# A cross-attention block: fixed operand rows by another queue, start loads in another order, and the last iteration's output work on VectorE

**Trace summary.** One profiled execution on the slowest core, in us unless ns is written; L12 is line 12 of the kernel. 1 busy time (PEld: TensorE's weight loads), 2 busy tenths in 40 slices (PEclk: granted clock), 3 DMA queues, 4 the chain that ended last, 5 costly groups with the idle time before them and its releaser, 6 DMA issues.

```text
span 437.9 us, 9780 instructions
## 1 busy us (share of the span) xinstructions
PE 379.1 (87%) x3804; PEld 207.2 (47%) x3804; DVE 315.1 (72%) x624; ACT 254.9 (58%) x350; POOL 213.0 (49%) x175
## 2 busy tenths in 40 slices
PE   7859679999999989999999999998999987878730
PEld 5425334564446545554455454654455444444310
DVE  2137746566888688886898688868888699886526
ACT  2123236666656776676666765677667664667631
POOL 6452541707452675447571785167545754153260
PEclk9979969999999999999999999999999998999885
DMA  6585462521343053603452144304350220010002
GB/s 195 102 241 137 137 196 73 191 81 53 120 145 125 7 167 132 190 3 115 139 182 60 52 167 150 122 5 171 138 180 4 75 99 30 4 49 4 1 17 79
DMA packets 28877, 45.33 MB, mean 104 GB/s; under 512 B 4256, under 2 KB 11040, under 8 KB 28832
## 3 DMA queue, kind: packets, MB, share of 16 engines
q1 hardware_dynamic: 26512, 39.47, 28.8%
q0 software_dynamic: 1008, 3.67, 2.4%
q10 hardware_dynamic: 1312, 1.58, 1.4%
HBM read 13.76 MB, written 4.19 MB: 41 GB/s over the span
## 4 chain that ended last, share of the span: by engine, by line
PE 61%; ACT 13%; SPq 9%; issue 6%; DVE 5%; DMA 2%; POOL 2%; ACTq 0%; POOLq 0%; DVEq 0%
PE ps_o L880 15%; PE ps_side L788 11%; PE ps_t L849 10%; ACT probs L512 10%; PE ps_s L827 8%; PE ps_side L781 6%; SPq L280 5%; PE ps_s L857 3%; PE ps_side L805 3%; SPq L267 3%; PE ps_t L857 3%; ACT oT L519 2%; DVE block_max L649 2%; DMA stack_K<-parts_k 1%; PE ps_side L797 1%
## 5 line engine op out<-in xcount | busy, mean ns | idle before, releaser
L649 DVE TENSOR_REDUCE block_max<-ps_s 128x8 f32<-128x1024 f32 x160 | 193.8, 1220 | 63.5 <-PE ps_s L857 62.7
L512 ACT ACTIVATE probs<-ps_t 128x1024 f32<-128x1024 f32 x150 | 153.4, 1022 | 77.4 <-PE ps_t L857 76.7
L880 PE MATMUL ps_o<-probs,v_op 128*32 128x512 f32 (+3 forms) x1024 | 90.5, 448 | 4.9 <-ACT probs L512 4.9
L827 PE MATMUL ps_s<-stack_K,stack_Q 53*128 53x384 f32 (+3 forms) x512 | 81.1, 376 | 9.8 <-DMA stack_Q<-parts_q 5.1
L849 PE MATMUL ps_t<-stack_Q,stack_K 55*128 55x384 f32 (+2 forms) x480 | 70.0, 349 | 19.6 <-ACT probs L512 14.2
L827 PEld LDWEIGHTS ps_s<-stack_K,stack_Q 53*128 53x128 f32 x512 | 41.6, 189 | 67.9 <-issue 42.0
L459 POOL TENSOR_TENSOR acc<-acc,base 128x256 f32<-128x256 f32 x32 | 23.3, 728 | 74.9 <-DVE acc L692 73.8
L849 PEld LDWEIGHTS ps_t<-stack_Q,stack_K 55*128 55x128 f32 x480 | 39.6, 189 | 38.1 <-ACT probs L512 31.3
L418 POOL TENSOR_TENSOR parts_k<-proj_k,parts_k 128x512 fp32r<-128x512 f32 x14 | 17.8, 1270 | 61.8 <-ACT parts_k L537 61.8
L857 PE MATMUL ps_s<-triangle,select 64*128 64x128 bf16 (+1 forms) x680 | 46.0, 214 | 0.0
L857 PE MATMUL ps_t<-triangle,select 64*128 64x128 bf16 (+1 forms) x600 | 38.7, 208 | 0.0
(11 more groups left out here) (108 smaller groups left out, 489.8 us busy)
## 6 DMA issues: line engine op xcount, KB each, us to landing
stack_K<-parts_k SPq DMA_DIRECT2D x96, 128.0 KB, 2.8
stack_Q<-parts_q SPq DMA_DIRECT2D x90, 128.0 KB, 2.9
ctxT_sb<-in_ctxT SPq DMA_DIRECT2D x8, 512.0 KB, 3.5
x_sb<-in_x SPq DMA_DIRECT2D x8, 512.0 KB, 4.1
xT_sb<-in_xT SPq DMA_DIRECT2D x7, 512.0 KB, 3.6
out<-y POOLq DMA_DIRECT2D x7, 512.0 KB, 3.4
stack_Q<-parts_q ACTq DMA_DIRECT2D x6, 128.0 KB, 5.4
xT_sb<-in_xT ACTq DMA_DIRECT2D x1, 512.0 KB, 9.5
```

The lines of the kernel that those rows point to most:

```text
L512: nc.scalar.activation(probs[:, slot:slot + 2, :], t_banks(b, j)[:], ACT.Exp, scale=SCALE).then_inc(p_ready, 1)
L649: v.tensor_reduce(dst, ps_s[n % 2][:].rearrange("p b (c k) -> p (b c) k", k=P), AX.X, ALU.max)\
L827: mm(banks[:, s, c:c + w], q_s[rows, pair, tile * P:(tile + 1) * P], k_s[rows, pair, 0:w], start=(k == 0), stop=False, skip_group_check=True)
L880: last = mm(ps_o[r * VC:(r + 1) * VC, S - w:S], v_op[b % 2][:, tile, 4 * group + r, :], probs[:, slot, c:c + w], start=(tile == 0), stop=( ...
```

**Starting point.**

| what | value |
|---|---|
| time, median of 3 runs | 438.29 us (437.45 to 438.78) |
| the profiled execution, its time and its span | 439.7 us, 437.9 us |
| busy: PE, DVE, ACT, POOL | 379.1, 315.1, 254.9, 213.0 us |
| the chain that ended last, by engine | PE 61%, ACT 13%, SPq 9%, issue 6%, DVE 5% |
| of it, the two lines that issue stack strips and fixed rows from SyncE (L280, L267) | 5% and 3% of the span |
| SyncE issues the four fixed-row DMAs of the first buffer | first at 5.73 us |
| ScalarE scales output rows (L570) | 32 times, 590 ns each |
| ScalarE copies an output group (L519), the one at the end | 0.69 us at 420.16 us |

**Reference program.**

```python
Q = relu(x @ Wq + bq);  K = relu(ctx @ Wk + bk);  V = relu(ctx @ Wv + bv)   # 8 x 512 x 256
s = per-head Q @ K.T / sqrt(16)
s = NEG where the key row of ctx sums to 0, and where key > query           # causal
p = softmax(s), times 0 where the query row of x sums to 0
o = per-head p @ V, heads side by side, plus x
out = gamma * (o - mean) / (std + 1e-8) + beta                             # per row, std with n - 1
```

**Change tried.** The fixed rows are split by halves of the stack, with a semaphore for each half, and issued from GpSimd instead of SyncE: the first half of buffer 0 before GpSimd makes the identity and the triangles, the second half after them, and buffer 1 after `values(0)`. SyncE's start is now wk, ctx, x transposed; V's weights and bias go to ScalarE's queue behind wq and the small biases. The low part of the first Q half is computed by VectorE, and its two strips are issued by SyncE. In the last iteration VectorE copies the output groups, adds the last group's residual, and normalises and scales the rows of the batch before the last in other steps than before. GpSimd's gamma and beta for that batch come between residual 0 and residual 1. The last batch's rows have a buffer of their own, `y_last`.

```diff
+NORM_LAST = {0: (0,), 2: (1, 2), 3: (3, 4), 4: (5, 6)}
+Y_LAST = 5
...
-        def fix_rows(eng, i):
+        def fix_rows(eng, i, hf):
...
-                    eng.dma_start(stack[o][i][first:first + rows, :, :].bitcast(F32),
-                                  fixed[o][:].unsqueeze(1).to_broadcast([rows, PAIRS, S])).then_inc(fixed_in[i], 16)
+                    eng.dma_start(stack[o][i][first:first + rows, hf * 4:hf * 4 + 4, :].bitcast(F32),
+                                  fixed[o][:].unsqueeze(1).to_broadcast([rows, PAIRS // 2, S])).then_inc(fixed_in[i][hf], 16)
...
             load_ctx(0)
-            load("V", (wv_sb[:, :, 0:D], wvT.rearrange("(c p) n -> p c n", p=P)),
-                 (bv_sb[:, 0:D], bv.partition_broadcast(P)))
-            sp.wait_ge(fixed_ready, 2)
-            fix_rows(sp, 0)
+            load_xT(0)
             stack_half(sp, "K", 0, 0)
+            stack_half(sp, "Q", 0, 0, (1,))
             stack_mask(0, 0)
             stack_mask(0, 1)
...
             load_x(0)
-            fix_rows(sp, 1)
...
+            pool.wait_ge(fixed_ready, 2)
+            fix_rows(pool, 0, 0)
             g.affine_select(out=ident[:], in_=ident[:], compare_op=ALU.not_equal, fill=1.0, base=0,
...
             pool.wait_ge(const_ready, N_CONST_POOL + N_CONST_DVE)
-            steps.done(g.memset(v_op[0][:], 0.0))
+            fix_rows(pool, 0, 1)
...
-            low("Q", 0, 0)
             value_sum(0)
+            steps.done(g.memset(v_op[0][:], 0.0))
+            low("Q", 0, 1)
             values(0)
-            low("Q", 0, 1)
+            for hf in range(HALVES):
+                fix_rows(pool, 1, hf)
             steps.done(g.memset(v_op[1][:], 0.0))
-            for t in range(B + 1):
+            for t in range(B):
...
+            addend(B - 1)
+            residual(B - 1, 0)
+            leave(B - 2)
+            residual(B - 1, 1)
+            residual(B - 1, 2)
...
+            act.dma_start(w_sb["Q"][:], wqT.rearrange("(c p) n -> p c n", p=P)).then_inc(w_in["Q"], 16)
             act.dma_start(b_sb["K"][:], bk).then_inc(w_in["K"], 16)
             act.dma_start(b_sb["Q"][:], bq).then_inc(w_in["Q"], 16)
-            act.dma_start(w_sb["Q"][:], wqT.rearrange("(c p) n -> p c n", p=P)).then_inc(w_in["Q"], 16)
-            act.dma_start(xT_sb[:], xT[0].rearrange("(c p) s -> p c s", p=P)).then_inc(xT_in, 16)
+            act.dma_start(wv_sb[:, :, 0:D], wvT.rearrange("(c p) n -> p c n", p=P)).then_inc(w_in["V"], 16)
+            act.dma_start(bv_sb[:, 0:D], bv.partition_broadcast(P)).then_inc(w_in["V"], 16)
...
-            stack_half(act, "Q", 0, 0)
+            stack_half(act, "Q", 0, 0, (0,))
...
+                if n == B * GROUPS:
...
+                    v.tensor_tensor(acc[b % 2][:, :, cols], acc[b % 2][:, :, cols], base[:, :, cols], ALU.add)\
+                        .then_inc(resid_ready, 1)
+
+            def copy_output(b, i):
...
+                v.tensor_scalar(oT[i % 2][:], ps_o[:], least_denom[:], None, ALU.add).then_inc(o_copied, 1)
+
+            def scale_rows(b):
...
+                    v.tensor_scalar(y[:, q, :], acc[b % 2][:, q, :], rstd[:, q:q + 1], shift[:, q:q + 1],
+                                    ALU.mult, ALU.add).then_inc(y_ready, 1)
...
             low("K", 0, 0)
+            low("Q", 0, 0)
...
+                    if t == B:
+
+                        if (m - LAG) % GROUP_STEPS == 0:
+                            copy_output(B - 1, (m + STEPS - LAG) // GROUP_STEPS - 1)
+                        for step in NORM_LAST.get(m, ()):
+                            normalise(B - 2, step)
+                        if m == Y_LAST:
+                            scale_rows(B - 2)
```

More of the change, by code:

```diff
@@ L190, in xattn @@
         y = sb("y", [P, NT, D], F32)
+        y_last = sb("y_last", [P, NT, D], F32)
         ps_s = [ctx.enter_context(nc.psum_tensor(f"ps_s{i}", [P, 2, S], F32)) for i in range(2)]
@@ L202, in xattn @@
         fixed_ready = sem("fixed_ready")
-        fixed_in = [sem(f"fixed_in{i}") for i in range(2)]
+        fixed_in = [[sem(f"fixed_in{i}{hf}") for hf in range(HALVES)] for i in range(2)]
         ctx_in = sem("ctx_in")
@@ L266, in fix_rows, with stack_half @@
                     first = s * SUB + COARSE
-                    eng.dma_start(stack[o][i][first:first + rows, :, :].bitcast(F32),
-                                  fixed[o][:].unsqueeze(1).to_broadcast([rows, PAIRS, S])).then_inc(fixed_in[i], 16)
-        def stack_half(eng, o, b, hf):
+                    eng.dma_start(stack[o][i][first:first + rows, hf * 4:hf * 4 + 4, :].bitcast(F32),
+                                  fixed[o][:].unsqueeze(1).to_broadcast([rows, PAIRS // 2, S])).then_inc(fixed_in[i][hf], 16)
+        def stack_half(eng, o, b, hf, chosen=(0, 1)):
             if b >= 2:
@@ L274, in stack_half @@
             for r, part in sorted(enumerate(K_PART if o == "K" else Q_PART), key=lambda row: row[1]):
+                if part not in chosen:
+                    continue
                 if part == 1:
@@ L323, in stack_mask @@
                 else:
-                    sp.wait_ge(fixed_in[b], 4 * 16)
+                    sp.wait_ge(fixed_in[b][hf], 4 * 16)
                 for s in range(2):
@@ L372, in _ @@
                 sp.wait_ge(last_scaled, q + 1)
-                sp.dma_start(out[B - 1, q * P:(q + 1) * P, :], y[:, q, :]).then_inc(last_out, 16)
+                sp.dma_start(out[B - 1, q * P:(q + 1) * P, :], y_last[:, q, :]).then_inc(last_out, 16)
             sp.wait_ge(last_out, NT * 16)
@@ L567, in scale_rows @@
                     act.wait_ge(norm_ready, b + 1)
-                    if b >= 1:
+                    if 1 <= b < B - 1:
                         act.wait_ge(out_done, b * 16)
-                nc.scalar.activation(y[:, q, :], acc[b % 2][:, q, :], ACT.Identity, bias=shift[:, q:q + 1],
+                nc.scalar.activation((y if b < B - 1 else y_last)[:, q, :], acc[b % 2][:, q, :], ACT.Identity, bias=shift[:, q:q + 1],
                                      scale=rstd[:, q:q + 1]).then_inc(y_ready, 1)
+            act.dma_start(w_sb["Q"][:], wqT.rearrange("(c p) n -> p c n", p=P)).then_inc(w_in["Q"], 16)
             act.dma_start(b_sb["K"][:], bk).then_inc(w_in["K"], 16)
             act.dma_start(b_sb["Q"][:], bq).then_inc(w_in["Q"], 16)
-            act.dma_start(w_sb["Q"][:], wqT.rearrange("(c p) n -> p c n", p=P)).then_inc(w_in["Q"], 16)
-            act.dma_start(xT_sb[:], xT[0].rearrange("(c p) s -> p c s", p=P)).then_inc(xT_in, 16)
+            act.dma_start(wv_sb[:, :, 0:D], wvT.rearrange("(c p) n -> p c n", p=P)).then_inc(w_in["V"], 16)
+            act.dma_start(bv_sb[:, 0:D], bv.partition_broadcast(P)).then_inc(w_in["V"], 16)
             act.wait_ge(ones_ready, 1)
@@ L593, in _ @@
                         exponentials(b, j)
-                        if j % GROUP_STEPS == 0 and j > 0:
+                        if j % GROUP_STEPS == 0 and j > 0 and b < B - 1:
                             copy_output(b, j // GROUP_STEPS - 1)
-                    if j == 0 and t >= 1:
+                    if j == 0 and 1 <= t < B:
                         copy_output(t - 1, GROUPS - 1)
@@ L602, in _ @@
                         high(HIGH[m][0], t + 1, HIGH[m][1])
-                    if m in Y_STEPS and t >= 2:
+                    if m in Y_STEPS and 2 <= t < B:
                         scale_rows(t - 2, Y_STEPS.index(m))
@@ L694, in output_group @@
                                 ALU.mult).then_inc(read["O"], 1)
+                if n == B * GROUPS:
+                    cols = slice(64 * i, 64 * i + 64)
+                    dve.wait_ge(read["O"], n)
+                    dve.wait_ge(base_ready, B)
+                    v.tensor_tensor(acc[b % 2][:, :, cols], acc[b % 2][:, :, cols], base[:, :, cols], ALU.add)\
+                        .then_inc(resid_ready, 1)
+            def copy_output(b, i):
+                n = b * GROUPS + i
+                dve.wait_ge(pv_done, (n + 1) * PV_STEPS)
+                if n >= 2:
+                    dve.wait_ge(made["O"], n - 1)
+                v.tensor_scalar(oT[i % 2][:], ps_o[:], least_denom[:], None, ALU.add).then_inc(o_copied, 1)
+            def scale_rows(b):
+                dve.wait_ge(norm_ready, b + 1)
+                dve.wait_ge(out_done, b * 16)
+                for q in range(NT):
+                    v.tensor_scalar(y[:, q, :], acc[b % 2][:, q, :], rstd[:, q:q + 1], shift[:, q:q + 1],
+                                    ALU.mult, ALU.add).then_inc(y_ready, 1)
             def normalise(b, step):
@@ L751, in _ @@
                         query_masks(t)
-                    if m in NORM and t >= 2:
+                    if m in NORM and 2 <= t < B:
                         normalise(t - 2, NORM[m])
+                    if t == B:
[5 more added lines that the diff above has]
+                            scale_rows(B - 2)
             for step in range(4 + NEWTON):
@@ L758, in _ @@
                 dve.wait_ge(y_ready, (B - 1) * NT + q + 1)
```

(7 more changed lines are left out.)

**Forecast.** The prediction took queues at both ends, not TensorE's steady loop, to bound the change's effect: 5 us gained at the start plus 4.3 us at the end, 438.3 - 9.3 = 429.0 us, range 425.0 to 433.0.

**After the run.** The kernel now needs 0.67% more time.

| | before | the whole change |
|---|---|---|
| time, median of 20 runs | 437.55 us (435.4 to 439.03) | 441.22 us (437.57 to 450.51) |
| ratio to before | | 1.0067, 95% interval 1.0039 to 1.0095 |
| the profiled execution, its time and its span | 439.7 us, 437.9 us | 444.11 us, 442.4 us |

The change makes the kernel slower by 0.67%.

The account below looks back on a forecast made before the run.

Parts of the forecast that it names:

- The last residual on VectorE gains 3.3 us: At the end: VectorE adds the last residual in 0.42 us, so statistics start near 423.3 instead of 426.63, 3.3 us gained.
- Copies and scalings taken off ScalarE give 1 us more: At the end: ScalarE's copies and scalings between the last exponentials, moved away, give perhaps 1 us more.
- Buffer 1's eight issues fall where GpSimd has slack: Near the start: GpSimd's fixed-row issues cost about 0.81 us each, and buffer 1's eight fall in its slack.
- The K strips go out near 10.5 us at 0.6 us each, and the first score comes at 21.5 us, 6 us earlier: At the start: off the fixed-row queue, K strips leave near 10.5 us, Q's by about 17, first score near 21.5.
- The 1 us set aside for crowding: At the start: 1 us taken off the 6 us gain for crowded transfers and the next batch's context, needed sooner.
- The constants are delayed to about 12 us, before V needs them: At the start: fixed-row issues delay GpSimd's constants to about 12 us, still before V needs them.
- The strongest way to end slower: At the start: issues at 2.56 us each put the first score near 31, time about 439.7 us; chance of slower 0.03.

**Why the prediction was wrong.**

The forecast was 429.0 us: 5 us gained at the start, because the stack strips leave SyncE's queue earlier, and 4.3 us at the end, because VectorE takes the last residual and other output work. Measured were 441.22 us, a ratio of 1.0067 (1.0039 to 1.0095) to the kernel before.

**Main cause.** In the last iteration VectorE's copy of the second output group stands behind the normalisation and scaling of the batch before the last. TensorE waits 5.05 us for it and then runs at half clock for nearly 8 us. With the last two normalisation steps and the scaling put behind that copy, and nothing else altered, the kernel took 435.04 us, ratio 0.9924 (0.9888 to 0.9959): the loss became a gain. **Second cause.** GpSimd's fixed-row transfers for buffer 1 fall on the strips of the second Q half, the DMAs that lay the projected heads in the operand stacks: TensorE waits 6.43 us, and in the profiled execution runs at half clock until about 62 us. With those transfers issued some 10 us later the kernel took 438.82 us, ratio 0.9997 (0.9967 to 1.0026): the loss is gone, and nothing more. With both corrections it took 430.83 us, ratio 0.9838 (0.9797 to 0.9879), 7.1 us less than before where 9.3 were forecast. The forecast's start also counted on a first score 6 us earlier, and it came 1.24 us earlier in the changed kernel and 1.68 with both corrections. That this is what is still missing is argued; no run moved the first score alone.

Point by point:

- *The last residual on VectorE gains 3.3 us.* Right as a step: it took 0.42 us and the statistics came right behind it. With the copy in a better place the stretch from the first transposing back to the last statistics was 20.6 us instead of 26.2 before, 5.6 us less, where the forecast for the end was 4.3; part of that is the clock, which was 0.66 from 405 to 410 us before and 1.00 with the copy moved.
- *Copies and scalings taken off ScalarE give 1 us more.* This step failed. It counted what ScalarE was relieved of and not what VectorE's order did to the copy, which came 5.05 us too late for TensorE. The kernel before already showed the price: beside one of GpSimd's sums a step on 128x4 elements took 2.21 us instead of 0.17. There TensorE waited only 0.56 us for what stood behind it; the change put a copy that TensorE waits for behind two such steps.
- *Buffer 1's eight issues fall where GpSimd has slack.* This step failed as well: GpSimd had slack; the DMA engines had not. The issues cost 0.55 to 0.62 us each, less than the 0.81 us assumed. But the transfers, 0.40 MB, took 100 us of engine time, and issued after the value sum of the second batch, with little else moving, they still took 10.4 us from the first issue to the last landing. The forecast priced the issue and not the transfer.
- *The K strips go out near 10.5 us at 0.6 us each, and the first score comes at 21.5 us, 6 us earlier.* The cost per strip failed. The first K strip went out at 9.49 us, but the six took 11.34 us instead of 8.75 (one issue alone 6.31). The last two Q strips, which the change put behind them on SyncE and which were to be out by 17, were issued from 20.95 us, and the first score, which waits for them, came at 26.15, 1.24 us earlier. The kernel before had shown that the queue was not all: its six K strips took 8.75 us although the last fixed-row issue was over at 12.07 us, before the first of them. The trace of the changed kernel shows buffer 0's fixed rows on the DMA engines at the same time. That they are what held the strips is argued from the same pattern later on; no run left them out. The 1 us set aside for crowding was far too little.
- *The constants are delayed to about 12 us, before V needs them.* Nearly right: they were ready at about 11.4 us, and V's first product waited 1.67 us for the last of them.
- *The strongest way to end slower was a GpSimd issue as dear as SyncE's worst, 2.56 us.* The time came out near the 439.7 us named there, by luck and another way: no issue took over 0.74 us.

The Trainium skill, page "DMA: Bandwidth & Descriptors", section "Rules for kernel authors", says that spreading DMAs over the issuing engines does not help bandwidth, since all run on the same 16 DMA engines. By that rule the trace agrees: issued by GpSimd, buffer 1's fixed rows still stretched five strips of the second Q half to 12.12 us of SyncE's time, where all six took 4.73 us with the rows issued some 10 us later.

Open: why these transfers are so slow. Each writes 5 or 7 rows of a stack and repeats its source four times, for half of the stack, and they go by GpSimd's queue; which of these makes them cost 4.3 times the others per MB was not separated. The traces narrow it: over the first 60 us the packets of all data queues took 701 us of engine time in the changed kernel, 199 of them for the fixed rows of both buffers, and 583 us in the kernel before, for nearly the same bytes (9.63 and 9.71 MB). So the same rows, whole and from SyncE's queue, took some 80 us, an estimate: dear too, but the halves from GpSimd's queue took over twice as much. The same page says that a DMA whose outermost dimension is under 16 is confined to at most that many engines; no view here splits the DMA engines.

**What to carry to other kernels.**

- Work moved to an idle engine joins that engine's order. Before moving a step that TensorE waits for, list what stands ahead of it there, and look in the old trace for steps of that engine that take ten times their usual time.
- A DMA put on another queue frees the issuing engine, not the DMA engines. Price the transfer by itself, and put it where no strip is in flight and before its own reader: here one place was some 10 us too early (TensorE waited 6.43 us) and another too late (8.85 us).
- When a change has parts at both ends of a kernel, time each alone. Here each part alone was within half a per cent of no change, and with one wait taken out of each the whole was 1.6% faster.

**What the runs showed of the hardware that was not expected.**

- After the gap that ended at 46.09 us the granted clock stayed at 0.50 until about 62 us, though TensorE was busy for 15.7 of the 16 us from 46 to 62. The first four matmuls of the V projection in that stretch took 2.08 us; in the kernel before, at clock 1.00, 1.14 us. The same start left the clock at 0.50 until about 58 us after a gap of 5.16 us with the old end, and until about 53 us after one of 5.87 us with the corrected end. After the gap at the end, some 5.05 us in all three traces that have it, the lower clock lasted 6 to 8 us. So a gap of 5 to 6 us costs more than its own length, and not always the same: one run of the changed kernel took 437.57 us at a mean clock of 0.956, another 444.11 us at 0.941.
- A VectorE step on 128x4 elements with both inputs in SBUF took 1.74 and 1.99 us beside GpSimd sums, ending as they ended, and 0.16 us elsewhere. A copy of 128x512 from PSUM, beside such a sum nearly all the time, took 0.75 us.
- An issue of a strip from SyncE took 0.6 us as a rule, and one took 5.04 us while buffer 1's fixed rows, issued by GpSimd, were moving. With these rows issued some 10 us later all six strips together took 4.73 us.
